# Two sets of edge columns: the second is sorted between the folds of the first

## What was changed

The columns are cut into two sets, each sorted by itself as 128 x 2048 pairs: 1870 columns of edges in the first and 1646 in the second, which become 2016 and 1792 tiles with their fillers. A layer so has 3808 tiles in 119 bodies of 32 tiles. The first set is sorted ahead of the first layer. The second set's stages are cut into slots of one operation each, five to a stage, and five slots are issued per eleven tiles between the folds of the first set's tiles. Both loops over those 63 bodies (VectorE's and TensorE's) are written out; TensorE's transposes of the second set stand between its products. Groups have four tiles instead of eight, the row and place buffers half their size, and products take four banks of PSUM, the transposes the other four. Records become three planes in HBM, the table addresses lie in HBM too and are loaded per eight tiles. A filler's source is no longer row 0 but a row that depends on its partition and column. GpSimd's cleaning of the sources goes to VectorE.

```diff
-SORT_COLS = 4096
-COLUMN_BITS = 12
-PHASES = 19
+SORT_COLS = 2048
+COLUMN_BITS = 11
+PHASES = 18
...
-QUARTER = 8
-BODY_TILES = 4 * QUARTER
+QUARTER = 4
+BODY_GROUPS = 8
+BODY_TILES = BODY_GROUPS * QUARTER
...
+STAGE_SLOTS = 5
+IDLE_SLOTS = 4
+SLOTS, SLOT_TILES = 5, 11
...
             def load_edges(y, i):
+                for h in range(4):
+                    wait_past(sp, folded[y][(2 * h + 1) % 4], i * 2 + ((2 * h + 1) // 4 - 1))
+                    tiles = bass.ds(i * BODY_TILES + h * HALF_TILES, HALF_TILES)
+                    sp.dma_start(edges[h][:, :].rearrange("p (w t) -> p w t", w=PLANES),
+                                 sorted_v[:, :, tiles]).then_inc(edges_in[y][h], 16)
+                    sp.dma_start(tile_place[h][:, :], places_v[:, tiles]).then_inc(edges_in[y][h], 16)
...
             def gather_rows(y, source):
-                @each_turn(pool, TURNS)
+                @each_turn(pool, BODIES)
                 def _(i):
...
+                    for q in range(BODY_GROUPS):
...
+                        pool.wait_ge(edges_in[y][q // 2], edges_so_far)
+                        wait_past(pool, products[y][q % 4], uses_so_far[q // 4])
                         for t in range(QUARTER):
+                            at = q % 2 * QUARTER + t
                             pool.indirect_dma_start(
+                                rows[:, q % 4 * QUARTER + t, :], None, source,
+                                bass.IndirectOffsetOnAxis(edges[q // 2][:, at:at + 1], 0),
+                            ).then_inc(gathered[y][q % 4], 16)
...
+            turning = turns(1)
+            due = next(turning)
+            for i in range(SET_BODIES[0]):
+                for q in range(BODY_GROUPS):
+                    multiply(0, i, q)
+                    while due == i * BODY_GROUPS + q:
+                        due = next(turning, None)
...
+            sorting = sort(0)
+            for c in range(COUNT_CHUNKS):
+                for _ in range(2 * STAGE_SLOTS):
+                    next(sorting)
+                highs_lows(1, c)
...
+            make_keys(1)
+            fill_bins(1)
+            for _ in sorting:
+                pass
...
+            def fold(y, i, q, ahead, between):
+                q2, at = (q + 2) % BODY_GROUPS, q % 2 * QUARTER
+                _, off = nc.values_load_multi_w_load_instructions(
+                    tile_place[q // 2][0:1, at:at + QUARTER], engines=[dve.engine],
...
+                dve.wait_ge(products[y][q % 4], i * 2 + (q // 4 + 1))
+                for t in range(QUARTER):
+                    into = table[:, bass.ds(off[t], 2 * DIM)]
...
+                    dve.tensor_tensor(into, into, product_ps(q, t), ALU.add).then_inc(
+                        folds[y] if t < QUARTER - 1 else folded[y][q % 4], 1)
+                    if ahead:
+                        if t == 0:
+                            dve.wait_ge(edges_in[y][q2 // 2], i * 32 + (32 if q2 > q else 64))
+                        made = weights(q2, t)
+                    between(q * QUARTER + t)
...
+            sorting = sort(1)
+
+            for i in range(SET_BODIES[0]):
+                def sort_between(tile):
+                    t = i * BODY_TILES + tile
+                    for _ in range((t + 1) * SLOTS // SLOT_TILES - t * SLOTS // SLOT_TILES):
+                        next(sorting, None)
+
+                if i == SET_BODIES[0] - 1:
+                    assert next(sorting, True)
+                for q in range(BODY_GROUPS):
+                    fold(0, i, q, True, sort_between)
+            with dve.Fori(SET_BODIES[0], BODIES - 1) as i:
+                fold_all(0, i)
```

More of the change, by code:

```diff
@@ L109, in column_bit, with before_turn, halves_done, group_of @@
     return j - COLUMN_BITS if j >= COLUMN_BITS else j
[L112 to L120, removed]
+def before_turn(z, k, j):
+    return z == 0 and COLUMN_BITS <= k < PHASES and (j == 0 or (k > COLUMN_BITS and j == COLUMN_BITS))
+def halves_done(z, k, j):
+    turns = 0 if z else turns_before(k, j) + before_turn(z, k, j)
+    return stage_of(k, j) + 1 + turns
+def group_of(k, j, slot):
+    n = stage_of(k, j) * STAGE_SLOTS + turns_before(k, j) * IDLE_SLOTS + slot
+    return (-(-(n + 1) * SLOT_TILES // SLOTS) - 1) // QUARTER
 def partners(keys, j, mirrored):
@@ L179, in bass_graph_session_scores @@
         table_b = table[:, :].rearrange("p (j d) -> p j d", d=DIM)
-        work = sb("work", [P, 8192], F32)
-        side = sb("side", [P, 4096], F32)
+        S = SESSION_GROUPS * LENGTH
+        room = sb("room", [P, 12288 + PART * DIM + S + 4 * LENGTH], F32)
+        work, side, patterns = room[:, 0:8192], room[:, 8192:12288], room[:, 12288:12288 + PART * DIM]
         def in_table(at, cols, dt=F32):
             return table[:, at:at + cols].bitcast(dt)
-        keys = [in_table(k * SORT_COLS, SORT_COLS) for k in range(2)]
@@ L188, in bass_graph_session_scores @@
[L188 to L214, removed]
@@ new lines, in plane @@
+        def plane(x, z, dt=I32):
+            return x[:, 0:SET_TILES[z]].bitcast(dt)
+        src_plane = [plane(keys[1][1], 0), plane(vals[1][1 - last_vals], 1)]
+        val_plane = [plane(vals[1][1], 0, F32), plane(keys[1][last_keys], 1, F32)]
+        near_int = [plane(keys[z][1 - last_keys], z) for z in range(SETS)]
+        near_plane = [plane(work[:, 2048:4096], 0, F32), near_int[1].bitcast(F32)]
+        place_plane = [plane(work[:, 0:2048], 0)[0:1], plane(room[:, 12288:], 1)[0:1]]
+        place_step = [plane(table[:, 4 * C:5 * C], 0)[0:1], plane(keys[1][1 - last_keys], 1)[0:1]]
@@ new lines, in sorted_of, with by_block @@
+        def sorted_of(x, z):
+            return x.rearrange("p (m c) -> p c m", m=TURN_BLOCKS)[:, 0:SET_TILES[z] // TURN_BLOCKS, :]
+        def by_block(x):
+            return x.rearrange("p (c m) -> p c m", m=TURN_BLOCKS)
+        at = 5 * C
+        src, dst, val, dst_ok, key_high = (
+            in_table(at + k * EDGE_COLS, EDGE_COLS, F32 if k == 2 else I32) for k in range(5))
+        at += 5 * EDGE_COLS
+        halves = in_table(at, HALF_COLS, BF16)
+        high, low = halves[:, 0:HALF_COLS], halves[:, HALF_COLS:2 * HALF_COLS]
@@ new lines, in bass_graph_session_scores @@
+        at += HALF_COLS
+        MOST = max(COUNT_CHUNK)
+        is_high = [in_table(at, HIGHS * MOST // 2, BF16), in_room(0, HIGHS * MOST // 2, BF16)]
+        at += HIGHS * MOST // 2
+        is_low = [in_table(at, LOWS * MOST // 2, BF16), in_room(8192, LOWS * MOST // 2, BF16)]
+        assert at + LOWS * MOST // 2 <= TABLE_WORDS and HIGHS * MOST // 2 <= 2560 and LOWS * MOST // 2 <= 4096
+        high_i, low_i = in_room(4096, EDGE_COLS, I32), in_table(0, EDGE_COLS, I32)
+        emb_part = side[:, 0:EMB_BLOCKS * DIM].rearrange("p (j d) -> p j d", d=DIM)
@@ L294, in bass_graph_session_scores @@
         mix_ps, emb_ps, select_ps = banks[:, 7, 0:128], banks[:, 7, 128:256], banks[:, 7, 256:384]
-        dst_loaded = sem("dst_loaded")
+        dst_loaded = [sem(f"dst_loaded{z}") for z in range(SETS)]
         edges_loaded = sem("edges_loaded")
@@ L321, in bass_graph_session_scores @@
[L321 to L326, removed]
+        vals_split = [sem(f"vals_split{z}") for z in range(SETS)]
@@ new lines, in bass_graph_session_scores @@
+        sort_step = [sem(f"sort_step{z}") for z in range(SETS)]
+        compared = [sem(f"compared{z}") for z in range(SETS)]
+        swapped = [sem(f"swapped{z}") for z in range(SETS)]
+        vals_copied = [sem(f"vals_copied{z}") for z in range(SETS)]
+        keys_turned = [sem(f"keys_turned{z}") for z in range(SETS)]
+        vals_turned = [sem(f"vals_turned{z}") for z in range(SETS)]
+        keys_placed = [sem(f"keys_placed{z}") for z in range(SETS)]
+        src_split = [sem(f"src_split{z}") for z in range(SETS)]
@@ new lines, in bass_graph_session_scores @@
+        near_split = [sem(f"near_split{z}") for z in range(SETS)]
+        place_step_made = [sem(f"place_step_made{z}") for z in range(SETS)]
+        places_made = [sem(f"places_made{z}") for z in range(SETS)]
+        near_turned = [sem(f"near_turned{z}") for z in range(SETS)]
+        vals_taken = [sem(f"vals_taken{z}") for z in range(SETS)]
+        heads_saved = [sem(f"heads_saved{z}") for z in range(SETS)]
+        records_saved = [sem(f"records_saved{z}") for z in range(SETS)]
+        rest_zeroed = sem("rest_zeroed")
@@ L394, in _ @@
         def _(sp):
-            sp.dma_start(dst, edge_dst).then_inc(dst_loaded, 16)
+            for z in range(SETS):
+                cols = slice(SET_AT[z], SET_AT[z] + SET_COLS[z])
+                sp.dma_start(dst[:, cols], edge_dst[:, cols]).then_inc(dst_loaded[z], 16)
             sp.dma_start(src, edge_src).then_inc(edges_loaded, 16)
@@ L403, in _ @@
             sp.dma_start(bv_sb[:, :], bv).then_inc(weights_loaded, 16)
[L405 to L411, removed]
-            def load_edges(y, i):
[L414 to L426, removed]
-                load_edges(0, i)
-            for q in range(4):
```

(257 more changed lines are left out.)

560 lines of the change are left out of this document (259 added, 301 removed).

## What the kernel has to compute

```python
h = acc = item_emb                                # 37501 x 128, f32
for _ in range(2):
    h = segment_sum(vals[:, None] * h[cols], rows, num_segments=37501)
    acc = acc + h
g = acc / 3
hidden = g[items]                                 # 1024 sessions of 50 items
seq = take_along_axis(hidden, alias[:, :, None], axis=1)
q, k, v = seq.sum(1) @ Wq.T + bq, seq @ Wk.T + bk, seq @ Wv.T + bv
w = softmax(einsum('bd,bld->bl', q, k) / sqrt(128))
scores = (12 * normalize(einsum('bl,bld->bd', w, v))) @ normalize(g).T
```

## The kernel as it stood

| | |
|---|---|
| median of three runs | 12864.22 us (12858.5 to 12871.07) |
| profiled execution, own time | 12869.41 us |
| profiled execution, span | 12867.6 us |
| busy: PE, DVE, ACT, POOL | 6403.2, 7784.8, 1106.9, 7458.4 us |
| chain that ended last, by engine | POOL 52%, issue 22%, DVE 16%, DMA 5%, PE 3% |

### Profiler output for the unedited kernel

How to read it: one execution, slowest core, us unless ns; L and a number is a source line. 1 busy time by engine, 2 the same in 40 slices (tenths; PEclk the granted TensorE clock), 3 DMA queues, 4 the chain that set the end, 5 groups by cost and what they waited for, 6 DMA issues and landing times.

```text
span 12867.6 us, 119930 instructions
## 1 busy us (share of the span) xinstructions
PE 6403.2 (50%) x32675; PEld 5826.4 (45%) x32675; DVE 7784.8 (60%) x16663; ACT 1106.9 (9%) x847; POOL 7458.4 (58%) x7770
## 2 busy tenths in 40 slices
PE   3001100455555555555553555655555555553677
PEld 3001100455555555555553555555555555553233
DVE  8999999655555555555555555555555555555343
ACT  1333333000000000000000000000000000002223
POOL 1000000677777777777774777777777777774432
PEclk9996555777777777777776777777777777776788
DMA  0000000222222222222227222222222222227887
GB/s 18 0 0 0 0 0 0 65 53 53 53 53 53 53 53 53 53 53 53 53 53 95 58 58 58 58 58 58 58 58 58 58 58 58 54 53 89 157 185 205
DMA packets 541929, 744.14 MB, mean 58 GB/s; under 512 B 265521, under 2 KB 378802, under 8 KB 540850
## 3 DMA queue, kind: packets, MB, share of 16 engines
q0 software_dynamic: 248320, 509.06, 20.0%
q1 hardware_dynamic: 293554, 234.46, 5.6%
HBM read 545.14 MB, written 197.79 MB: 58 GB/s over the span
## 4 chain that ended last, share of the span: by engine, by line
POOL 52%; issue 22%; DVE 16%; DMA 5%; PE 3%; another core or an unknown queue 1%; POOLq 0%; ACT 0%; SPq 0%; DVEq 0%; ACTq 0%
POOL work L504 52%; DMA out_scores<-side 4%; DVE table L956 3%; DVE table L955 3%; DVE table L995 2%; DVE table L996 2%; PE banks L659 2%; DVE table L990 1%; PE banks L543 1%; DMA edges<-sorted_edges 1%; DVE patterns L1204 0%; DVE side L1206 0%; POOL work L526 0%; DMA work<-in_emb,edges 0%
## 5 line engine op out<-in xcount | busy, mean ns | idle before, releaser
L597 PE MATMUL banks<-work 128*128 128x128 f32 x29440 | 5439.9, 370 | 4165.4 <-DMA work<-h_table,edges 2025.9
L597 PEld LDWEIGHTS banks<-work 128*128 128x128 f32 x29440 | 5265.0, 282 | 4340.4 <-DMA work<-h_table,edges 2113.6
L1079 DVE TENSOR_TENSOR table<-table,banks 128x256 f32 x7360 | 3021.2, 410 | 4339.8 <-PE banks L597 4245.0
L504 POOL DMA_INDIRECT work<-in_emb,edges x3680 | 3513.3, 955 | 3378.1 <-DMA edges<-sorted_edges 2231.5
L504 POOL DMA_INDIRECT work<-h_table,edges x3680 | 3515.1, 955 | 1241.4 <-issue 1141.6
L1059 DVE TENSOR_SCALAR work<-patterns,edges 128x256 f32<-128x256 f32 x7360 | 3019.4, 411 | 0.1
L568 PE MATMUL banks<-ident,table 128*128 128x128 f32 x416 | 76.5, 367 | 1829.9 <-DVE table L957 1815.5
L568 PEld LDWEIGHTS banks<-ident,table 128*128 128x128 f32 x416 | 71.7, 197 | 1834.9 <-issue 947.9
L526 POOL DMA_INDIRECT work<-g_table,group_items x400 | 397.3, 993 | 628.5 <-PE banks L641 409.9
L725 ACT COPY table<-table 128x4096 f32<-128x4096 f32 x170 | 612.9, 3605 | 1453.4 <-DVE table L996 949.6
L786 ACT ACTIVATE side<-table 128x896 f32 (+1 forms) x42 | 39.8, 949 | 4690.9 <-DVE table L1079 4682.3
(11 more groups left out here) (156 smaller groups left out, 1935.9 us busy)
## 6 DMA issues: line engine op xcount, KB each, us to landing
out_scores<-side SPq DMA_DIRECT2D x288, 512.0 KB, 2.7
work<-in_emb,edges POOLq DMA_INDIRECT x3680, 2.5
work<-h_table,edges POOLq DMA_INDIRECT x3680, 2.5
h_table<-table SPq DMA_DIRECT2D x1, 18816.0 KB, 67.9
side<-in_emb SPq DMA_DIRECT2D x98, 192.0 KB
g_table<-table SPq DMA_DIRECT2D x1, 18816.0 KB, 67.8
edges<-sorted_edges SPq DMA_DIRECT2D x920, 12.0 KB, 1.7
work<-g_table,group_items POOLq DMA_INDIRECT x400, 11.2
```

Source lines behind the costliest of these rows:

```text
L504: pool.indirect_dma_start(rows[:, q * QUARTER + t, :], None, source, bass.IndirectOffsetOnAxis(edges[q][:, t * RECORD:t * RECORD + 1], 0), ...
L597: last = pe.matmul(product_ps(q, t)[:, h * DIM:(h + 1) * DIM], places[:, (q % 2) * QUARTER + t, h * P:(h + 1) * P], rows[:, q * QUARTER + ...
L1079: dve.tensor_tensor(into, into, product_ps(q, t), ALU.add).then_inc(folds[y] if t < QUARTER - 1 else folded[y][q], 1)
```

## Forecast, written ahead of the run

It took VectorE's sort until the first gather at 2280 us, then GpSimd's gathers at 1.265 us per tile, as the bounds. Sum: 12864 - 1100 + 324 + 110 = 12198, about 12200 us, range 12080 to 12430.

## On the chip

Faster: a run takes 2.4% less time than it did.

| | before | after |
|---|---|---|
| median | 12865.94 us (12858.5 to 12871.07, 4 runs) | 12548.61 us (12533.0 to 12571.92, 4 runs) |
| profiled execution, span | 12867.6 us | 12569.7 us |
| busy: PE, DVE, ACT, POOL | 6403.2, 7784.8, 1106.9, 7458.4 us | 6715.5, 7841.2, 1096.3, 8311.1 us |

The ratio is 0.9756, with a 95% interval of 0.974 to 0.9771: 317 us faster, where 666 us had been forecast.

A forecast was written before the change was run, and what follows sets the result against it.

The forecast's parts named there:

- the two large terms: Before the first gather, 1100 us less from the halved sort; in both layers, 324 us more for added tiles.
- The earlier start: Front of the kernel: with only the first set sorted ahead, the first gather comes near 1180 us, 1100 us less.
- The added tiles: Both layers, on GpSimd: 128 more tiles per layer at 1.265 us each, 324 us more.
- the second sort would move under the tiles: First layer: second sort runs under the first set's 2016 tiles, GpSimd pacing at 2550 us, VectorE level at about 2630 us.
- the term of 110 us: First set's tiles: 110 us added for the stretch where VectorE comes level with GpSimd, and for small stalls.
- VectorE's overload: First set's tiles: folds, weights, sort slots and register loads take VectorE about 2630 us against GpSimd's 2550; least certain term.
- The case in which the kernel would have become slower: First set: slots stall VectorE, a tile takes over 1.65 us instead of 1.27, time about 12950 us; chance of slower 0.04.

## Review

### Why the prediction was half right

The prediction had the direction and the two large terms, and missed the time: 12200 us with a range of 12080 to 12430 was forecast, and 12549 us was measured.

**The earlier start held.** The first gather was put at 1180 us, and it starts at 1105.57 us instead of 2280.12 us: 1175 us gained where 1100 had been forecast. Halving the columns nearly halved the operations (2295 to 1217 ns). Where the 75 us more come from was not taken apart.

**The added tiles held, a little high.** The 256 tiles more in two layers were put at 324 us. The second layer, 4656.9 us before from its first gather to its last, takes 4780.1 us: 123 us for 128 tiles where 162 were forecast, because a tile now takes 1.255 us instead of 1.265.

**The step that failed is that the second sort would move under the tiles, paced by GpSimd at 2550 us, with 110 us for that stretch.** It added the busy times of VectorE and compared them with GpSimd's, as if both could run side by side. The first set's 2016 gathers took from 1105.6 to 4309.7 us, 3204 us: the term of 110 us measured 654 us. The cause, and the main one of the missing time: a gather stands still while VectorE runs an operation that reads two tensors from SBUF, and 838 of the second sort's 873 operations do (the other 35 take their values from PSUM). It shows inside the gather, 1126 ns in the first layer against 951 ns in the second, 666 us over 3808 gathers. With as many operations of the same length on the second set's columns, which these two runs leave unsorted, but with one operand in PSUM, the gathers took 951 ns and the kernel 11929.94 us; with both in SBUF 1128 ns and 12611.89 us on the same chip. So the second sort's operations in that stretch, 1041 us in all when their lengths are summed, made the gathers 666 us longer: nearly two thirds of it wasn't hidden.

**VectorE's overload, named as the least certain term, did not come.** The forecast put VectorE level with GpSimd there. In the changed kernel VectorE is busy 2030 us of the 2750 us from 1250 us on and waits for TensorE's products, which wait for gathers. When one operand of the sort's operations came from PSUM it was busy 2396 us of 2750 and the gathers did not slow down.

**The case in which the kernel would have become slower did not come either.** It took slots, the places between folds where one operation of the second sort is issued, that stall VectorE on its exchange, on ScalarE or on a transpose. In the trace VectorE stood idle for 0.0 us ahead of these operations, and leaving out the second set's transposes and their copies altogether changed nothing (a ratio of 0.9775 against 0.9756). Yet the size it named was not far off, by luck and not by its mechanism: 1.59 us per tile in the first set (3204 / 2016) against 1.65 us. By the forecast's own terms the gain would be gone at 1.65 us (12864 - 1100 + 324 + 2016 x 0.38 = 12854); the 12950 us that it named there come out only with the 110 us for the same stretch added as well (12964).

Sum, from the two profiled executions: 1175 us for the earlier start, less 789 us in the first layer (5449.0 against 4660.1 us; 120 us are its 128 tiles at the second layer's 1.255 us per tile, 4780.1 - 4660.1, and the other 669 us are the hold, 666 us by the gathers' lengths), less 123 us in the second layer, plus 25 us between the layers and 10 us behind them, is 298 us, the difference of the spans 12867.6 and 12569.7.

On the Trainium skill, "SBUF — State Buffer", section "Who interferes with whom": VectorE's second SBUF input comes through a read interface shared with GpSimd, so that an operation with two SBUF inputs contends with a GpSimd instruction that reads SBUF. The runs agree: 951 against 1128 ns by the place of one operand alone. An indirect DMA, whose row offsets lie in SBUF, behaves as such a reader here. That it is the offsets' reading that waits was not tried.

### What to carry to other kernels

Free time of VectorE is not free for GpSimd: before work is moved under GpSimd's gathers, look at where its operands lie, and count each operation with two SBUF inputs as time in which a gather may stand still (here 666 us of 1041). Read the mean length of the binding engine's own instruction, stage by stage: a change inside the instruction shows in no list of waits. Where one operand lay in PSUM, as with the folds' products and in the run with PSUM operands, the two engines ran side by side.

### What the runs showed of the hardware that was not expected

- To the sort's operations a gather is sensitive at its beginning. Of them, 363 started 0.05 to 0.15 us after a gather, and those gathers were 1.14 us longer than 0.945 us on average. Where a gather met only one, with its operands in SBUF, and that one started 0.2 to 0.7 us after it (179 cases), the gather was at most 0.004 us longer. Held gathers then start in step with the slots: three in a row began 0.10 or 0.11 us ahead of a slot (3001.23, 3003.67, 3006.11 us), so that the worst case repeats. In each of these three the gather had started first and was still the one to wait.
- The hold is one-sided in these traces: the sort's operation at 1024 columns took 1217 ns beside gathers, and 1215 ns in the kernel before, where no gather ran beside the sort.
- Beside folds and matrices of edge values alone, without the sort, a gather is hardly touched: of the first set's 2016 gathers 941 met no operation of the sort, half of them took 0.944 us or less and 99 of 100 at most 1.03 us. The second layer shows the hold again, without any sort: 41 of its 3808 gathers took 1.1 to 1.32 us, and 36 of these met one 0.55 us operation that adds two tensors from SBUF (`table<-table,room` 128x384).
- Reading two tensors from SBUF is not the only thing that holds a gather. After the second sort has ended, two operations with a single tensor input, in SBUF (TENSOR_SCALAR 128x1792 int32, 1.68 and 1.66 us, at 4204.84 and 4207.75 us), met gathers of 2.57 and 2.59 us, and they began 0.76 and 0.80 us after the gather. The matrices of edge values, TENSOR_SCALAR 128x256 f32, did not do this. What tells them apart was not tried; for the time here such operations are too few to matter.
